# Turning the experts' input tiles on VectorE instead of TensorE, with x loaded in four 32-partition transfers

## The chip, the core and the metric

The kernel runs on one NeuronCore of one Trainium2 chip. The core has five engines with queues of their own: TensorE (PE in the profile, its weight loads apart as PEld), VectorE (DVE), ScalarE (ACT), GpSimd (POOL) and SyncE (SP), which here only starts transfers. They meet through semaphores. 16 DMA engines move data between DRAM and the on-chip memory SBUF; TensorE writes to PSUM, which VectorE and ScalarE can read and write. The metric is the device time of one execution in microseconds, the median over runs; lower is better.

## The reference

A perceiver-like block in three stages, each added to its input (x is 32 x 64 tokens of 512 numbers). Stage 3 is the one that is touched:

```python
x = x + xattn(layernorm(x), ctx_1024, ...)      # attention against 1601 context rows per batch entry
x = x + recurrence(layernorm(x), ...)           # 64 sequential steps, gated, then layernorm and Wo
x = x + ffn(layernorm(x), gate_w, gate_up_proj, down_proj)

# ffn: a mixture of 8 experts, top 2 of each token
routing_weights = softmax(hidden @ gate_w.T); topk_weights, topk_indices = top_k(routing_weights, 2)
gate_up = einsum('th,ehq->teq', hidden, gate_up_proj); gate, up = split(gate_up, 2)
expert_outputs = einsum('teq,eqh->teh', silu(gate) * up, down_proj)
out = sum(expert_outputs * routed[:, :, None], axis=1)
```

There are 2048 tokens, 8 experts, 512 features in and out and 512 hidden features per expert. The reference computes every expert for every token and weights by the routing; only the two chosen ones count.

## The kernel before, in words

Stages 1 and 2 take the first 900 us. During stage 2 each normalised token row is scattered by GpSimd to the DRAM tensor `routed_x`, into the regions of its two experts. At the end of stage 2 VectorE computes a plan (lines 1881 to 1908): `cnt`, tokens per expert; `nt`, tiles of 128 rows per expert; `te`, the tile at which each expert ends; and three tables with one entry per tile, `row_i` (first row in `routed_x`), `slot_i` (which of 3 weight slots) and `part_i` (which weight parts must have come).

Stage 3 (`experts`) then walks over 39 tiles, a number fixed in the program: enough for any routing, so the last tiles may hold no token. One tile t is 128 rows of one expert:

- SP loads the rows into `f_xt`, two buffers (line 2026).
- PE turns them with four 128x128 transposes against the identity into the PSUM bank `f_TX` (`turn_x`, line 2128), so that features lie on partitions.
- ACT rounds `f_TX` to `xH` (line 2192), DVE computes the rest `xL` = `f_TX` - `xH` (`low_x`, line 2231). Numbers are split in a high and a low part, and each product is three matmuls: high x high, high x low weight, low x high.
- PE does the products G (gate) and U (up), 12 matmuls each, into `f_G` and `f_U`.
- ACT takes silu of G (`sg`, line 2202); DVE multiplies by U to `f_h` (`gate`, line 2245).
- PE turns h into `f_TH` (`turn_h`, line 2136), ACT and DVE split it (`take_h`, `low_h`, line 2237), PE does the down product into `f_Dn` (12 matmuls), DVE copies it to `f_yt` (`take_y`, line 2251), SP stores it to `routed_y` (line 2031).

The order is written out by hand, staggered over tiles. On PE one turn of the loop is: G of tile t, turn_h of t-1, U of t, turn_x of t+1, down of t-1. On DVE: low_h of t-1, gate of t, low_x of t+1, take_y of t-1. On ACT: silu of t, take_h of t-1, take_x of t+1. On SP: load of t+2 once `f_TX` of t was written, store of t-1.

GpSimd prepares the weights of experts 1 to 7 (a cast and a subtraction per part, lines 2077 and 2059) and loads experts 3 to 7 when a slot is free (line 1950); DVE does the first expert's low parts (`low_first`, line 2225). Then GpSimd gathers, for each token, the first of its two result rows from `routed_y` once all but the last expert's tiles are stored, and the second once all experts' tiles are stored (lines 2092 to 2115), and adds part of them; DVE adds the others after its last tile (lines 2356 and 2364), and SP and ACT store the output.

Of the kernel before, what the change touches and what calls it, by code (L numbers as in the profile page):

```python
# [5 lines left out]
F32 = mybir.dt.float32  # L6
# [5 lines left out]
ALU = mybir.AluOpType  # L12
# [3 lines left out]
P = 128  # L16
# [1227 lines left out]
def recurrence(nc, sh, ident, x1, u_d, c_d, rw, rt, ex):  # L1244
# [6 lines left out]
    with ExitStack() as stack:  # L1251
# [452 lines left out]
        def _(dve):  # L1704
# [167 lines left out]
            def plan_constants():  # L1872
# [10 lines left out]
                                   step_no[:, None, :].to_broadcast([P, E, TILES]), ALU.is_gt))  # L1883
            then(dve.tensor_reduce(nt[:], more[:], axis=AX.X, op=ALU.add))

            then(dve.tensor_tensor(upto[:], low[:], nt[:, None, :].to_broadcast([P, E, E]), ALU.mult))
# [32 lines left out]
class Experts:  # L1919
# [28 lines left out]
    def load(self, eng, e, part):  # L1948
        s = e % self.SLOTS
        eng.dma_start(self.low[:, s, part].bitcast(F32), self.sources[part][e].rearrange("(c p) f -> p c f", p=P)  # L1950
                      ).then_inc(self.w_in[s] if e < self.SLOTS else self.w_next[part], 16)


def experts(nc, sh, ident, ex, rt, out):
# [7 lines left out]
    with ExitStack() as stack:  # L1962
        def sb(name, shape, dt=F32):
            return stack.enter_context(nc.sbuf_tensor(name, shape, dt))
# [6 lines left out]

        xt = [sb(f"f_xt{s}", [P, D]) for s in range(2)]
        high = ex.high
# [47 lines left out]
        def _(sp):  # L2021
            last_row = rt.rows - P

            def load(t, s):
                r = entry(sp, rt.row_i, t, 0, last_row)
                sp.dma_start(xt[s][:], rt.x_rows[bass.ds(r, P), :]).then_inc(x_in[s], 16)

# [94 lines left out]
        def _(pe):  # L2122
            def turn_x(t, s, n):
                pe.wait_ge(x_in[s], 16 * n)
                if later(t, 1):
                    pe.wait_ge(xL_ready, t)
                for c in range(C):
                    last = pe.transpose(TX[:, c * P:(c + 1) * P], xt[s][:, c * P:(c + 1) * P], ident[:])  # L2128
                last.then_inc(x_full, 1)

            def turn_h(t):
# [23 lines left out]

            def body(t, s, n):
                slot = entry(pe, rt.slot_i, t, 0, SLOTS - 1)
                parts = entry(pe, rt.part_i, t, 0, PARTS * (E - 1))
                pe.wait_ge(xL_ready, t + 1)
                pe.wait_ge(w_parts, pe.snap(parts + GATE + 1))  # L2160
                if later(t, 1):
                    pe.wait_ge(sg_ready, t)
                product(G, xH[s], xL[s], slot, GATE).then_inc(g_full, 1)
                if later(t, 1):
                    turn_h(t - 1)
                if not later(t, 1):
                    turn_x(t + 1, 1 - s, n)
                pe.wait_ge(w_parts, pe.snap(parts + UP + 1))
                product(U, xH[s], xL[s], slot, UP).then_inc(u_full, 1)
                if later(t, 1) and n is not None:  # L2170
                    turn_x(t + 1, 1 - s, n)
                if later(t, 1):
                    down(t - 1)

            pe.sem_inc(tile_done, 1)
            turn_x(0, 0, 1)
            body(0, 0, 1)
            with pe.Fori(0, TILES // 2 - 1) as i:
                body(2 * i + 1, 1, i + 2)
                body(2 * i + 2, 0, i + 2)  # L2180
            body(TILES - 2, 1, (TILES + 1) // 2)
            body(TILES - 1, 0, None)
            turn_h(TILES - 1)
# [36 lines left out]
        def _(dve):  # L2220
            def low_first(e, part):
# [3 lines left out]
                dve.tensor_tensor(raw, raw.bitcast(F32), high[:, e, part].bitcast(F32), ALU.subtract).then_inc(w_parts, 1)  # L2225

            def low_x(t, s):
                dve.wait_ge(xH_ready, t + 1)
                if later(t, 2):
                    dve.wait_ge(u_full, t - 1)  # L2230
                dve.tensor_tensor(xL[s][:], TX[:].rearrange("p (c i) -> p c i", c=C), xH[s][:].bitcast(F32),  # L2231
                                  ALU.subtract).then_inc(xL_ready, 1)
# [19 lines left out]

            def body(t, s, stored, more):
                if later(t, 1):
                    low_h(t - 1)
                else:
                    low_x(t + 1, 1 - s)
                    token_places()
                gate(t)
                if not later(t, 1):  # L2260
                    token_weights()
                if later(t, 1) and more:
                    low_x(t + 1, 1 - s)
                if later(t, 1):
                    take_y(t - 1, 1 - s, stored)
# [65 lines left out]

            low_first(0, GATE)
            low_first(0, UP)
            low_x(0, 0)
            low_first(0, DOWN)
            stored_counts()
            rank_weights()
            body(0, 0, 0, True)
            body(1, 1, 0, True)
            body(2, 0, 0, True)  # L2340
            body(3, 1, 1, True)
            body(4, 0, 1, True)
            with dve.Fori(2, TILES // 2 - 1) as i:
                body(2 * i + 1, 1, i, True)
                body(2 * i + 2, 0, i, True)
            body(TILES - 2, 1, TILES // 2 - 1, True)
            body(TILES - 1, 0, TILES // 2 - 1, False)
            low_h(TILES - 1)
# [68 lines left out]
```

## Time and profile before

| what | value |
|---|---|
| median of 3 runs | 1295.41 us (1295.37 to 1298.61) |
| span of the profiled execution, first to last instruction | 1291.8 us |
| PE busy | 1199.7 us (93%) |
| DVE busy | 724.5 us (56%) |
| ACT busy | 451.4 us (35%) |
| POOL busy | 592.5 us (46%) |
| mean granted TensorE clock over the span | 0.975 |

The profile lists one execution; its own time is given as the span, and the runs' times stand 3.6 us above it (1295.41 - 1291.8). Times in the trace count from the span's start; the experts' stage begins at about 906 us. A busy PE says little by itself, since matmuls overlap; what counts is which wait ends last at each place.

### The profile page before, as it was taken

What the parts mean: (1) busy time and instruction counts of PE and PEld (TensorE: products, weight loads), DVE (VectorE), ACT (ScalarE), POOL (GpSimd) and SP (SyncE); (2) the same over time, 40 slices, a digit from 0 to 9 for tenths busy, and PEclk for the clock granted to TensorE, in tenths of its full rate; (3) what the DMA queues carried; (4) which work ended last, traced back from release to release, by engine and by line L of the source; (5) the groups of instructions that cost most, each with busy time, mean ns of one, the idle gap of its engine ahead of it and who ended that gap; (6) DMA issues with size and microseconds to landing.
All of it is one profiled execution on the core that took longest, in us unless ns stands there. A gap on an engine that the chain in (4) does not pass through costs nothing. (4 is left out here: it accounts for less than half of the span.)

```text
span 1291.8 us, 29814 instructions
## 1 busy us (share of the span) xinstructions
PE 1199.7 (93%) x10484; PEld 737.6 (57%) x10485; DVE 724.5 (56%) x1508; ACT 451.4 (35%) x1006; POOL 592.5 (46%) x641
## 2 busy tenths in 40 slices
PE   2899999999999999999989699996799999999993
PEld 1344444444444444444457477774688888888882
DVE  5555567655557755556379768887532232323235
ACT  3443445443445543445146234443112121111110
POOL 1113333223333222333059578886396665521972
PEclk9999999999999999999999799997899999999997
DMA  9645665455676555667365567642124344412556
GB/s 332 242 165 185 229 236 204 159 186 169 224 236 218 165 181 168 210 221 225 118 222 147 172 168 242 203 136 107 50 81 166 118 154 155 153 58 75 156 159 187
DMA packets 110308, 225.50 MB, mean 175 GB/s; under 512 B 10104, under 2 KB 46584, under 8 KB 106144
## 3 DMA queue, kind: packets, MB, share of 16 engines
q1 hardware_dynamic: 94032, 181.32, 42.2%
q0 software_dynamic: 10288, 33.57, 7.7%
q10 hardware_dynamic: 5920, 9.72, 2.4%
q8 instruction: 42, 0.69, 0.2%
q14 instruction: 26, 0.21, 0.1%
HBM read 178.95 MB, written 45.61 MB: 174 GB/s over the span
## 5 line engine op out<-in xcount | busy, mean ns | idle before, releaser
L340 POOL TENSOR_TENSOR wb<-wb,w 128x512 f32<-128x512 f32 x120 | 149.4, 1278 | 328.5 <-ACT wb L526 328.5
L410 PE MATMUL S<-ctxT,x 32*64 32x416 f32 (+1 forms) x4096 | 185.4, 511 | 13.3 <-DVE ctxT L666 13.3
L410 PEld LDWEIGHTS S<-ctxT,x 32*64 32x64 f32 x4096 | 108.9, 133 | 91.1 <-issue 44.0
L648 DVE STREAM_TRANSPOSE ctxT<-ctx_one 128x1024 f32<-128x1024 f32 (+1 forms) x128 | 115.0, 947 | 23.4 <-DMA ctx_one<-in_ctx_dram 23.3
L445 PE MATMUL O<-ctx_one,probsT 128*64 128x512 f32 (+1 forms) x448 | 110.4, 608 | 0.0
L540 ACT ACTIVATE x<-S,w2R,w3R 128x128 f32<-128x128 f32 x256 | 93.6, 492 | 19.2 <-PE S L401 19.2
L2059 POOL TENSOR_TENSOR w_low<-w_low,w_high 128x2048 fp32r<-128x2048 f32 x21 | 96.8, 4611 | 1.7
L2237 DVE TENSOR_TENSOR f_hL<-f_TH,f_hH 128x512 fp32r<-128x512 f32 x39 | 27.0, 692 | 116.8 <-ACT f_hH L2197 116.8
L2202 ACT ACTIVATE sg<-f_G 128x512 f32<-128x512 f32 x39 | 23.3, 598 | 194.3 <-PE f_G L2144 194.3
L526 ACT ACTIVATE wb<-w,hcb 128x512 f32<-128x512 f32 x120 | 77.6, 746 | 0.0
L1522 PE MATMUL Pb<-w_high 128*32 128x128 f32 x2016 | 69.8, 280 | 6.4 <-DVE w_high L1813 6.3
L592 ACT ACTIVATE ctxT<-S,nmx 128x768 f32<-128x768 f32 (+1 forms) x64 | 37.2, 593 | 104.8 <-DVE nmx L679 104.8
L673 DVE TENSOR_REDUCE mx<-S 128x1 f32<-128x832 f32 x16 | 16.4, 1025 | 91.9 <-PE S L410 91.9
L2142 PE MATMUL f_Dn<-w_high,f_hH 128*128 x156 | 64.8, 415 | 1.9 <-DVE f_hL L2237 1.6
L634 DVE BATCH_NORM_STATS2 stats<-x_sb 128x6 f32<-128x512 f32 x16 | 11.1, 692 | 96.3 <-DMA x_sb<-in_x_dram 96.3
L425 PE MATMUL Y<-wb,hcT 128*64 128x512 f32 x256 | 64.7, 605 | 0.0
L2142 PE MATMUL f_U<-w_high,f_xH 128*128 x156 | 64.3, 412 | 0.0
L1522 PEld LDWEIGHTS Pb<-w_high 128*32 128x32 f32 x2016 | 52.3, 111 | 20.7 <-DVE w_high L1813 17.3
L2142 PE MATMUL f_G<-w_high,f_xH 128*128 x156 | 61.6, 395 | 1.6 <-DVE f_xL L2231 1.6
L417 PE MATMUL Y<-w,f 128*128 128x512 f32 x128 | 61.8, 606 | 0.0
L519 ACT ACTIVATE tok_rows<-x_sb,nr,rstd 128x512 f32<-128x512 f32 x16 | 13.0, 813 | 139.0 <-POOL nr L333 139.0
L2144 PE MATMUL f_G<-w_high,f_xL 128*128 x156 | 61.5, 394 | 0.0
(294 smaller groups left out, 2582.5 us busy)
## 6 DMA issues: line engine op xcount, KB each, us to landing
ctx_one<-in_ctx_dram SPq DMA_DIRECT2D x64, 512.0 KB, 4.6
x<-in_ctx_dram SPq DMA_DIRECT2D x16, 1536.0 KB, 9.5
ctx_two<-in_ctx_dram SPq DMA_DIRECT2D x16, 1536.0 KB
ctx_one<-in_ctx_dram SPq DMA_DIRECT2D x64, 256.0 KB, 5.3
w_low<-_L_ffn_gate_up_proj_dram POOLq DMA_DIRECT2D x10, 1024.0 KB, 7.8
f_xt<-routed_x SPq DMA_DIRECT2D x39, 256.0 KB, 2.7
routed_y<-f_yt SPq DMA_DIRECT2D x39, 256.0 KB, 2.0
routed_y<-zero SPq DMA_DIRECT2D x24, 256.0 KB, 10.4
```

The costliest lines, as they stand in the source:

```text
L340: pool.tensor_tensor(wb[:, slot, b], wb[:, slot, b], w0[:, c], ALU.add).then_inc(wb_ready, 1)
L410: last = pe.matmul(S[64 * b:64 * b + 64, a, 0:tiles * Q], qr[a * Q:(a + 1) * Q, k, 64 * b:64 * b + 64], ctxT[a * Q:(a + 1) * Q, 0:tiles, b ...
L417: last = pe.matmul(Y[:], lhsT[:, c, :], w12[:, w + c, :], start=False, stop=(w > 0 and c == C - 1))
L425: last = pe.matmul(Y[64 * b:64 * b + 64, :], hcT[s][:, c, 64 * b:64 * b + 64], wb[:, c % 2, b, :], start=c == 0, stop=False)
L445: last = pe.matmul(O[64 * b:64 * b + 64, :], probsT[0:rows, n, 64 * b:64 * b + 64], src[0:rows, i, :], start=(n == 0), stop=(n == JT - 1))
L526: act.activation(wb[:, c % 2, b], w3[:, c], ACT.Copy, scale=hcb[:, c, b:b + 1]).then_inc(wb_step, 1)
L540: act.activation(qr[:, k, :], S[:, e, c * P:(c + 1) * P], ACT.Identity, scale=w3R[:, k:k + 1], bias=w2R[:, k:k + 1]).then_inc(q_ready, 1)
L648: return dve.transpose(ctxT[:, pos:pos + n, b], src[:, i:i + n, :].rearrange("p t (k r) -> p t k r", r=Q))
L1522: last = pe.matmul(Pb[o * B:(o + 1) * B, 0:P], src[:, c, prev, :], WrT[:, c, o * P:(o + 1) * P], start=(c == 0), stop=(c == C - 1))
L2059: pool.tensor_tensor(low, low.bitcast(F32), high[:, e % SLOTS, part].bitcast(F32), ALU.subtract).then_inc(w_parts, 1)
L2142: pe.matmul(bank[:], aH[:, c, :], high[:, slot, part, c, :], start=(c == 0), stop=False)
L2144: last = pe.matmul(bank[:], aL[:, c, :], high[:, slot, part, c, :], start=False, stop=(c == C - 1))
```

## The change

The load of x becomes four transfers. Transfer q brings the feature quarter q of all 128 rows into the partitions 32q to 32q+31: partition 32q+j holds rows j, 32+j, 64+j and 96+j, 128 numbers (512 bytes) each. VectorE then transposes 32x32 blocks: of each row piece it reads every fourth number, and writes to `f_TX`. The result has features on partitions, but in another order: partition p holds features 4p to 4p+3. The gate and up weights are loaded in the same order, (p c) instead of (c p). The down weights keep theirs. PE's transposes of x are gone. The plan has one more instruction, which raises `nt` to at least 1.

```diff
@@ -1882,6 +1882,7 @@
             then(dve.tensor_reduce(nt[:], more[:], axis=AX.X, op=ALU.add))
+            then(dve.tensor_scalar(nt[:], nt[:], 1.0, None, ALU.max))
 
@@ -1947,7 +1948,8 @@
     def load(self, eng, e, part):
         s = e % self.SLOTS
-        eng.dma_start(self.low[:, s, part].bitcast(F32), self.sources[part][e].rearrange("(c p) f -> p c f", p=P)
+        layout = "(c p) f -> p c f" if part == self.PARTS - 1 else "(p c) f -> p c f"
+        eng.dma_start(self.low[:, s, part].bitcast(F32), self.sources[part][e].rearrange(layout, p=P)
...
-        xt = [sb(f"f_xt{s}", [P, D]) for s in range(2)]
+        xz = [sb(f"f_xz{s}", [P, QUADS, P]) for s in range(2)]
...
                 r = entry(sp, rt.row_i, t, 0, last_row)
-                sp.dma_start(xt[s][:], rt.x_rows[bass.ds(r, P), :]).then_inc(x_in[s], 16)
+                for q in range(QUADS):
+                    part = rt.x_rows[bass.ds(r, P), q * P:(q + 1) * P].rearrange("(a j) e -> j a e", a=QUADS)
+                    sp.dma_start(xz[s][q * Q:(q + 1) * Q], part).then_inc(x_in[s], 16)
...
-            def turn_x(t, s, n):
-                pe.wait_ge(x_in[s], 16 * n)
-                if later(t, 1):
-                    pe.wait_ge(xL_ready, t)
-                for c in range(C):
-                    last = pe.transpose(TX[:, c * P:(c + 1) * P], xt[s][:, c * P:(c + 1) * P], ident[:])
-                last.then_inc(x_full, 1)
...
-                if not later(t, 1):
-                    turn_x(t + 1, 1 - s, n)
                 pe.wait_ge(w_parts, pe.snap(parts + UP + 1))
                 product(U, xH[s], xL[s], slot, UP).then_inc(u_full, 1)
-                if later(t, 1) and n is not None:
-                    turn_x(t + 1, 1 - s, n)
                 if later(t, 1):
                     down(t - 1)
...
+            def turn_x(t, s, loads):
+
+                dve.wait_ge(x_in[s], 16 * QUADS * loads)
+                dve.transpose(TX[:].rearrange("p (c a j) -> p a c j", c=C, a=QUADS),
+                              xz[s][:].rearrange("p a (r c) -> p a c r", c=C)).then_inc(x_full, 1)
+
...
                 if later(t, 1):
                     low_h(t - 1)
                 else:
+                    turn_x(t + 1, 1 - s, loads)
                     low_x(t + 1, 1 - s)
                     token_places()
+                if later(t, 1) and loads is not None:
+                    turn_x(t + 1, 1 - s, loads)
                 gate(t)
...
             low_first(0, GATE)
+            turn_x(0, 0, 1)
             low_first(0, UP)
             low_x(0, 0)
             low_first(0, DOWN)
```

Three places of the order. First VectorE's queue at the start of the stage, before: the first expert's three low parts (`w_low`) with the first tile's `xL` between them.

```order
L2219 UNCONDITIONAL_BRANCH
L2225 TENSOR_TENSOR w_low<-w_low,w_high 128x2048 x2
L2231 TENSOR_TENSOR f_xL<-f_TX,f_xH 128x512
L2225 TENSOR_TENSOR w_low<-w_low,w_high 128x2048
L2291 TENSOR_SCALAR c_stored<-te_i 128x2
```

The same place after:

```order
L2210 UNCONDITIONAL_BRANCH
L2216 TENSOR_TENSOR w_low<-w_low,w_high 128x2048
L2221 STREAM_TRANSPOSE f_TX<-f_xz 128x4x4x32
L2216 TENSOR_TENSOR w_low<-w_low,w_high 128x2048
L2228 TENSOR_TENSOR f_xL<-f_TX,f_xH 128x512
L2216 TENSOR_TENSOR w_low<-w_low,w_high 128x2048
```

The transposition of the first tile stands between the gate part's and the up part's subtraction, and `xL` behind the latter.

Second, VectorE's queue in the loop (one turn and the start of the next), before:

```order
L2237 TENSOR_TENSOR f_hL<-f_TH,f_hH 128x512
L2245 TENSOR_TENSOR f_h<-f_U,sg 128x512
L2231 TENSOR_TENSOR f_xL<-f_TX,f_xH 128x512
L2251 COPY f_yt<-f_Dn 128x512
L2237 TENSOR_TENSOR f_hL<-f_TH,f_hH 128x512
```

After:

```order
L2234 TENSOR_TENSOR f_hL<-f_TH,f_hH 128x512
L2221 STREAM_TRANSPOSE f_TX<-f_xz 128x4x4x32
L2242 TENSOR_TENSOR f_h<-f_U,sg 128x512
L2228 TENSOR_TENSOR f_xL<-f_TX,f_xH 128x512
L2248 COPY f_yt<-f_Dn 128x512
L2234 TENSOR_TENSOR f_hL<-f_TH,f_hH 128x512
```

The transposition of tile t+1 stands behind `hL` of t-1 and ahead of the product with U of t.

Third, TensorE's queue in the loop between the last matmul of U and the first of Dn, before (TENSOR_LOAD reads a table entry into a register):

```order
L2144 MATMUL f_U<-w_high,f_xL 128x512
L2124 ISA
L2128 MATMUL f_TX<-ident,f_xt 128x128 x4
L2018 ISA
L2018 TENSOR_LOAD slot_i
L2018 ISA x2
L2018 REGISTER_ALU
L2018 TENSOR_LOAD part_i
L2018 ISA x2
L2150 REGISTER_ALU
L2142 ISA
L2142 MATMUL f_Dn<-w_high,f_hH 128x512
```

After:

```order
L2140 MATMUL f_U<-w_high,f_xL 128x512
L2020 ISA
L2020 TENSOR_LOAD slot_i
L2020 ISA x2
L2020 REGISTER_ALU
L2020 TENSOR_LOAD part_i
L2020 ISA x2
L2146 REGISTER_ALU
L2138 ISA
L2138 MATMUL f_Dn<-w_high,f_hH 128x512
```

The four transposes and the wait for the load ahead of them are gone; the two table reads are where they were.

## Rows read from the trace of the kernel before

**Rows 1.** Stretches: length, busy us of PE, PEld, DVE, ACT, POOL; clock, DMA, GB/s

```profile
1103.50:1112.62 9.12, 9.12 (x45) 7.54 (x44) 2.77 (x4) 1.66 (x3) 0.00 (x0) 1.00 0.20 58
...
913.00:917.00 4.00, 3.98 (x9) 3.13 (x10) 3.90 (x10) 0.00 (x0) 0.00 (x0) 0.50 0.18 66
```

**Rows 2.** Chain that ended last, in the loop: start us, us, what

```profile
1109.37 0.23 PE f_U L2144
1109.60 0.44 PE f_TX L2128 x4
```

**Rows 3.** Stretch to the last used tile's result, line 2128 alone: PE, PEld, clock

```profile
913.00:1231.50 318.50, 20.92 (x140) 17.29 (x140) 0.99 0.36 118
```

**Rows 4.** Timeline of one turn of the loop: start us, us, engine, line, what

```profile
1107.62 0.69 DVE L2237 TENSOR_TENSOR f_hL<-f_TH,f_hH 128x512 fp32r<-128x512 f32 x1 [3.22 <-ACT f_hH L2197]
...
1109.63 0.69 DVE L2245 TENSOR_TENSOR f_h<-f_U,sg 128x512 f32<-128x512 f32 x1 [1.32 <-PE f_U L2144]
...
1110.69 0.69 DVE L2231 TENSOR_TENSOR f_xL<-f_TX,f_xH 128x512 fp32r<-128x512 f32 x1 [0.36 <-ACT f_xH L2192]
...
1112.64 0.39 PE L2142 MATMUL f_G<-w_high,f_xH 128*128 x1
...
1115.03 0.34 SPq L2026 DMA_DIRECT2D f_xt<-routed_x  x1
```

**Rows 5.** DVE's transposes by form: count, busy us, mean ns, idle before

```profile
L648 DVE STREAM_TRANSPOSE ctxT<-ctx_one 128x512 f32<-128x512 f32 x64 | 40.9, 679 | 10.8 <-DMA ctx_one<-in_ctx_dram 10.7
...
L1813 DVE STREAM_TRANSPOSE w_high<-w_high 128x128 f32<-128x128 f32 x64 | 19.9, 312 | 2.2
```

**Rows 6.** TensorE's queue reads tables, 1108 to 1113.4 us: ns min/median/max, first and last

```profile
L2018 PEldq TENSOR_LOAD <-slot_i x1: 302/302/302, 1109.5 to 1109.5; - x1
...
L2018 PEldq TENSOR_LOAD <-part_i x1: 301/301/301, 1110.2 to 1110.2; - x1
```

**Rows 7.** Timeline of the stage's start, plan and first tile

```profile
899.52 0.22 DVE L1886 TENSOR_TENSOR upto<-low,nt 128x64 f32<-128x64 f32 x1
...
906.63 4.49 DVE L2225 TENSOR_TENSOR w_low<-w_low,w_high 128x2048 fp32r<-128x2048 f32 x2 [2.31 <-PEq L1251]
...
912.09 0.69 DVE L2231 TENSOR_TENSOR f_xL<-f_TX,f_xH 128x512 fp32r<-128x512 f32 x1 [0.96 <-ACT f_xH L2192]
...
913.02 0.79 PE L2142 MATMUL f_G<-w_high,f_xH 128*128 x1 [1.59 <-DVE f_xL L2231]
```

**Rows 8.** The same start in the chain that ended last

```profile
907.58 2.69 DMA f_xt<-routed_x
910.31 1.13 PE f_TX L2128 x4
```

**Rows 9.** Transfers by line over the span: count, KB each, median us to landing

```profile
routed_x<-zero SPq DMA_DIRECT2D x15, 256.0 KB, 4.4
...
out_dram<-x SPq DMA_DIRECT2D x24, 64.0 KB, 1.9
```

**Rows 10.** Transfers issued from 1112 to 1123 us, while weights load

```profile
w_low<-in_L_ffn_down_proj_dram POOLq DMA_DIRECT2D x1, 1024.0 KB, 11.0
...
f_xt<-routed_x SPq DMA_DIRECT2D x1, 256.0 KB, 7.6
```

**Rows 11.** Timeline of POOL's gathers and of SP's output stores

```profile
1189.67 1.02 POOL L2092 DMA_INDIRECT w_high<-routed_y,c_place  x1 [50.04 <-DMA routed_y<-f_yt]
...
1229.49 0.99 POOL L2092 DMA_INDIRECT w_high<-routed_y,c_place  x1
...
1235.24 0.95 POOL L2092 DMA_INDIRECT w_high<-routed_y,c_place  x1 [4.76 <-DMA routed_y<-f_yt]
...
1275.80 12.97 SPq L2014 DMA_DIRECT2D out_dram<-x  x24
```

**Rows 12.** The chain that ended last, from the last used tile's store on

```profile
1232.36 2.04 DMA routed_y<-f_yt
...
1275.03 2.74 DVE x L2364 x4
```

More of the change, by code:

```diff
@@ L2154, in down, with body @@
                 product(Dn, hH, hL, slot, DOWN).then_inc(tile_done, 1)
-            def body(t, s, n):
+            def body(t, s):
                 slot = entry(pe, rt.slot_i, t, 0, SLOTS - 1)
@@ L2175, in _ @@
             pe.sem_inc(tile_done, 1)
-            turn_x(0, 0, 1)
-            body(0, 0, 1)
+            body(0, 0)
             with pe.Fori(0, TILES // 2 - 1) as i:
[L2179 to L2182, printed above, removed]
+                body(2 * i + 1, 1)
+                body(2 * i + 2, 0)
+            body(TILES - 2, 1)
+            body(TILES - 1, 0)
             turn_h(TILES - 1)
@@ L2251, in take_y, with body @@
                 dve.tensor_copy(yt[s][:], Dn[:]).then_inc(y_ready, 1)
-            def body(t, s, stored, more):
+            def body(t, s, stored, loads):
                 if later(t, 1):
@@ L2261, in body @@
                     token_weights()
-                if later(t, 1) and more:
+                if later(t, 1) and loads is not None:
                     low_x(t + 1, 1 - s)
@@ L2337, in _ @@
             rank_weights()
[L2338 to L2342, printed above, removed]
+            body(0, 0, 0, 1)
+            body(1, 1, 0, 2)
+            body(2, 0, 0, 2)
+            body(3, 1, 1, 3)
+            body(4, 0, 1, 3)
             with dve.Fori(2, TILES // 2 - 1) as i:
[L2344 to L2347, printed above, removed]
+                body(2 * i + 1, 1, i, i + 2)
+                body(2 * i + 2, 0, i, i + 2)
+            body(TILES - 2, 1, TILES // 2 - 1, TILES // 2 + 1)
+            body(TILES - 1, 0, TILES // 2 - 1, None)
             low_h(TILES - 1)
```

## The prediction

> **What bounds the kernel now.** I read the stretches first, then the chain that ended last, then the timeline of one turn of the loop, and last the two ends of the stage. In a turn of the experts' loop, 9.12 us for one tile, TensorE is busy all 9.12 us at full clock; VectorE works 2.77 us of it and ScalarE 1.66 [rows 1]. The chain there is TensorE alone, and the four transposes of x stand in it with 0.44 us [rows 2]. So what leaves TensorE's queue in the loop shortens it, as long as nothing else becomes late. The loop does not end the kernel, though. From the moment the last used tile's result is stored, the chain runs over GpSimd's second round of gathers and VectorE's last additions [rows 12], while TensorE still works on tiles without tokens. GpSimd had waited 4.76 us for that store [rows 11]. The gain is therefore counted up to that store, not up to the last tile, and it has to pass through GpSimd.
>
> **TensorE's part.** Line 2128 ran 140 times between the first product and the last used tile's result [rows 3]: 35 tiles of four. Each tile gives back 0.44 us [rows 2], in sum 35 x 0.44 = 15.4 us. A second way: 36 matmuls at the chain's 0.23 us are 8.28 of the 9.12 us, which leaves 0.84 for two sets of four (x and h), 0.42 each and 14.7 us in sum. The busy time of line 2128, 20.92 us, overlaps the neighbouring matmuls and is the most that could come back. I take 15.4, since the chain counts nothing twice, and keep 14.7 and 20.9 as ends.
>
> The Trainium skill (VectorE: DVE Perf Modes, "Rules for kernel authors") says to transpose 128x128 on TensorE whenever the result may go to PSUM, as it does here; its section "The three transpose paths" puts one at 390 ns on TensorE and 311 ns on VectorE. The trace agrees for VectorE (312 ns [rows 5]) and not for TensorE, where four in the pipeline take 0.44 us. By the page's figure the loop would gain 35 x 4 x 0.39 = 54.6 us, an estimate that gives some 1243 us.
>
> Nothing holds the gap open. After U, TensorE's queue reads two table entries before Dn's first matmul; the like pair ahead of G is read at 1109.5 and 1110.2 us, and G begins at 1112.64, 2.4 us behind the second [rows 4, 6], so the queue runs that far ahead and the reads stay hidden. `hL`, which Dn needs, ends at 1107.62 + 0.69 = 1108.31, 1.1 us before U is done (about 1109.4, the product with U waits for it until 1109.63 [rows 4]).
>
> **VectorE's part in the loop.** The trace has no transpose from strided data into PSUM. The nearest row is the SBUF one of the same size, 679 ns [rows 5]; I take 0.68. Below, 0.31 (a quarter of the size) is a floor. Above, reading every fourth number may cost up to four times as much, 2.72 us. It stands behind `hL` (ends 1108.31) and ahead of the product with U (begins 1109.63): a gap of 1.32 us, so at 0.68 it costs nothing. What is queued behind it are that product, `xL` of the next tile and the copy of Dn; TensorE's next G waits for `xL`. Without the transposes G would begin at 1112.64 - 0.44 = 1112.20. From the end of the transposition to `xL`'s end lie two VectorE operations, 0.03 + 0.66 + 0.69 = 1.38 us (0.66 a pitch back to back, estimated from 0.69 each), and 0.24 more to the matmul (912.78 to 913.02 [rows 7]). So the transposition may last until 1112.20 - 0.24 - 1.38 = 1110.58, that is 2.25 us, before TensorE waits. VectorE's load per turn rises from 2.77 to 3.45 us of 8.68.
>
> **The loads.** SP issues five transfers a tile instead of two; at 12.97 / 24 = 0.54 us each [rows 11] the four of x take 2.2 us. SP has time: a turn is 8.68 us. The load issued at 1115.03 [rows 4] is for the tile whose transposition comes two turns after the one at 1109.60, thus after 1126 us. The last quarter goes out 1.6 us later, at 1116.7, and has 9.5 us, 11 with VectorE's slack. Undisturbed that is plenty; while an expert's weights load, x took 7.6 us and the weights 11.0 [rows 10], and quarters of smaller pieces could be as late as the weights' own end, about 1126. Five experts load like this; 0 to 1 us each is the bound, and I take 0.
>
> **The start.** Here the change costs. The plan gets one operation of 8 columns, and its neighbour of 64 columns takes 0.22 us [rows 7], so 0.2 us, which moves everything behind it. Before, VectorE did the gate and up subtractions (4.49 us, 2.25 each) while x came, and `xL` followed ScalarE's rounding at once [rows 7, 8]. Now: the first quarter goes out at 907.58 + 0.2 = 907.8, the fourth three issues of 0.54 later at 909.4. A 64 KB transfer lands in 1.9 us, the 256 KB load in 2.69, and 256 KB in pieces of 512 bytes (the zero rows) in 4.4 [rows 8, 9]. The fourth quarter has landed at 911.3, 912.1 or 913.8; I take 2.3 us, 911.7, between the first two. Then the transposition 0.68, the up subtraction 2.25 (it now stands ahead of `xL` and outlasts ScalarE's 0.6 us), `xL` 0.69 and 0.24 to the matmul: 911.7 + 3.86 = 915.6 against 913.02 [rows 7]. That is 2.6 us late, from 2.1 to 4.6 at the ends. TensorE's four transposes at the start, 1.13 us [rows 8], are already out of this sum. The first product runs at the lower clock level for its first 4 us (0.50 of full, 1.2 GHz [rows 1]); TensorE's idle time before it was long already, so I leave that as it is, with 1 us either way.
>
> **The end.** GpSimd's first round of gathers runs from 1189.67 to 1229.49 + 0.99 = 1230.48, 40.8 us; the second begins 45.6 us after the first [rows 11]. That is five tiles, which shrink by 5 x 0.44 = 2.2 us. Of GpSimd's wait of 4.76 us some 2.5 us are left once its own two count reads (0.7 us each, estimated from the spacing of TensorE's reads [rows 6]) and the 0.84 us from landing to issue (1235.24 less 1234.40, [rows 11, 12]) are taken off; 2.2 fit, with 0.3 to spare. VectorE's last additions begin at 1275.03 and move with the gathers.
>
> **Sum.** -15.4 + 2.6 = -12.8 us. The profiled span goes from 1291.8 to 1279.0; the runs lie 3.6 us above the span (1295.41 less 1291.8), so 1282.6 us.
>
> **Rivals.**
> 1. The gain is eaten in part. GpSimd's first round outlasts the shorter tiles (0.3 us of room; a round 5% slower, 2 us, costs 1.7), x lands late under the weights (up to 5 us), the start costs 4.6. For it: these margins are thin. Against: each alone leaves most. With two of the three, -15.4 + 4.6 + 3 = -7.8: 1287.6, from 1285 to 1291.
> 2. TensorE does not close the gap: the two table reads or another wait come to light where the transposes stood, and the loop stays at 9.12. Against: rows 6. Then only the start is left, +2.6: 1298.
> 3. The other side: the strided transposition is slow and takes the place of the transposes. Place: VectorE, between `hL` and the product with U. It decides from 2.25 us on; at 2.25 + 0.37 = 2.6 us the waits of 34 turns (12.8 us) eat the whole gain. At four times the row, 2.72 us, G waits 0.47 a turn, 16 us, and the first transposition adds 2.0: -15.4 + 16.0 + 4.6 = +5.2, 1300.6 us. For it: nothing in the trace shows such a read. Against: 3.3 times the row before it costs anything. The skill's rule above would then be right in effect.
> 4. The raised `nt` adds tiles: only if an expert had no token, 8.7 us each before the store. Against: 2 x 2048 rows over 8 experts are 4 tiles on average. I give it no chance.
>
> **How the numbers follow.** Forecast 69%, with a range of its own from 1281.1 (15.4 against 2.1, and 1 us of clock) to 1286.3 (14.7 against 4.6, and 1 us). Rival 1: 17%. Rival 2: 6%. Rival 3: 8%. The measurement tells a change from none beyond about 0.3%, 3.9 us: below 1291.5 is faster, above 1299.3 slower. Forecast and rival 1 are faster, 86%; rival 2, and a sliver of rival 3, 7% the same; the rest of rival 3, 7% slower. The range must leave out no more than 2 in 10: 1279.5 to 1289.5 holds the forecast, a part of the way to the far end of 20.9 (1276.7) and most of rival 1.
>
> **What would show it.** In the changed profile: no transposes of x on TensorE, a turn of 8.68 us with TensorE busy throughout; a VectorE transposition of 0.6 to 0.8 us that ends before U does; no wait of G for `xL` after the first tile; the first G at 915 to 918; GpSimd's wait before its second round shrunk from 4.76 to about 2.5 us, still put down to the store. The prediction is wrong if G waits for `xL` in every turn (rival 3), if a turn stays near 9.1 us (rival 2), or if GpSimd's second round begins with no wait.

## The result, and the profile after

The changed kernel takes 1281.18 us (median of 4 runs, 1280.72 to 1283.24), beside 1296.12 us for the kernel before in the same series: a ratio of 0.9889, 95% interval 0.9877 to 0.9901. The forecast was 1282.6 us. The profiled execution took 1280.72 us, with a span of 1279.0 us, the very span that was forecast. That it came out to the tenth is partly luck, as the four stretches of the span show. They are cut at the stage's first subtraction of weights, the first product G and VectorE's copy of the last used tile's result.

| stretch, us | before | after | difference | forecast |
|---|---|---|---|---|
| start of the span to the first subtraction | 906.63 | 908.61 | +1.98 | +0.2 |
| from there to the first G | 6.39 | 8.51 | +2.12 | +2.4 |
| first G to the last used tile's copy | 318.47 | 302.74 | -15.73 | -15.4 |
| that copy to the end | 60.31 | 59.14 | -1.17 | 0 |
| span | 1291.8 | 1279.0 | -12.8 | -12.8 |

The stretches of the changed kernel first (length, busy us of PE, PEld, DVE, ACT, POOL, then the granted clock, the DMA share and GB/s): the beginning of the first G, and one turn of the loop from G to G, which answer to [rows 1].

```profile
917.00:921.00 4.00, 3.88 (x9) 3.12 (x10) 3.90 (x10) 0.00 (x0) 0.00 (x0) 0.50 0.09 26
...
1107.31:1115.94 8.63, 8.63 (x41) 7.15 (x40) 3.67 (x5) 1.67 (x3) 3.55 (x4) 1.00 0.74 251
```

A turn has gone from 9.12 to 8.63 us (8.68 forecast) with TensorE still busy throughout. VectorE's share rose by 0.90 us, more than the 0.68 that was added for it. The timeline of VectorE in that turn (start us, us, operation, and in brackets the idle time before it and what ended it) answers to [rows 4]:

```profile
1111.34 0.69 DVE L2234 TENSOR_TENSOR f_hL<-f_TH,f_hH 128x512 fp32r<-128x512 f32 x1 [3.04 <-ACT f_hH L2188]
1111.94 1.09 DVE L2221 STREAM_TRANSPOSE f_TX<-f_xz 128x512 f32<-128x512 f32 x1
1113.42 0.69 DVE L2242 TENSOR_TENSOR f_h<-f_U,sg 128x512 f32<-128x512 f32 x1 [0.39 <-PE f_U L2140]
1114.03 0.68 DVE L2228 TENSOR_TENSOR f_xL<-f_TX,f_xH 128x512 fp32r<-128x512 f32 x1
```

The transposition takes 1.09 us and fills most of the gap behind `hL`; the product with U still waits for U, but for 0.39 us where it waited for 1.32. The views of what TensorE and VectorE waited for over the whole span (us in total, times, longest) say the same:

```profile
PE f_G L2138 <- DVE f_xL L2228: 17.0, 1, 17.0
DVE f_h L2242 <- PE f_U L2140: 12.7, 33, 1.4
DVE f_TX L2221 <- DMA f_xz<-routed_x: 5.8, 6, 2.1
```

In this view G waits for `xL` once, at the start. The third row is the loads: six times the transposition waited for its data, 2.1 us at the start and five times in the loop, each time 13 to 14 us after the first of an expert's weights was requested. A small part of this reaches TensorE, in waits too short for the view, and shows in the length of the turns. Between the first turn and the last, all others take 8.63 to 8.65 us from G to G, but those at the two latest loads and right behind them take 8.71 and 8.77, 8.90 and 8.78, some 0.6 us more in all.

The timeline of the start answers to [rows 7, 8]:

```profile
908.61 2.29 DVE L2216 TENSOR_TENSOR w_low<-w_low,w_high 128x2048 fp32r<-128x2048 f32 x1 [2.17 <-PEq L1251]
913.01 1.09 DVE L2221 STREAM_TRANSPOSE f_TX<-f_xz 128x512 f32<-128x512 f32 x1 [2.11 <-DMA f_xz<-routed_x]
914.01 2.27 DVE L2216 TENSOR_TENSOR w_low<-w_low,w_high 128x2048 fp32r<-128x2048 f32 x1
916.20 0.67 DVE L2228 TENSOR_TENSOR f_xL<-f_TX,f_xH 128x512 fp32r<-128x512 f32 x1
917.12 0.79 PE L2138 MATMUL f_G<-w_high,f_xH 128*128 x1 [17.03 <-DVE f_xL L2228]
```

VectorE idles for 2.11 us between its first two operations while x lands, and then does the up subtraction with TensorE waiting. The end, from GpSimd's timeline, answers to [rows 11]:

```profile
1220.45 0.99 POOL L2096 DMA_INDIRECT w_high<-routed_y,c_place  x1 [0.15 <-issue]
1223.65 0.95 POOL L2096 DMA_INDIRECT w_high<-routed_y,c_place  x1 [2.21 <-DMA routed_y<-f_yt]
```

and from the chain that ended last, to [rows 12]:

```profile
1219.86 0.70 DVE f_yt L2248
...
1220.73 2.06 DMA routed_y<-f_yt
```

GpSimd's second round still begins on the store, with 2.21 us of its wait left of 4.76.

### The profile page after: what moved, and what is told of

Its sections match the earlier page's. It is cut to its first block and busy times, and to the rows that moved or that the text cites. A ratio compares the mean times of both kernels' runs of the same rounds, so it can differ in the third digit from the quotient of the medians.

```text
span 1279.0 us, 29853 instructions
## 1 busy us (share of the span) xinstructions
PE 1183.1 (93%) x10328; PEld 724.2 (57%) x10329; DVE 761.8 (60%) x1548; ACT 451.9 (35%) x1006; POOL 593.3 (46%) x641
## 5 line engine op out<-in xcount | busy, mean ns | idle before, releaser
L2138 PE MATMUL f_Dn<-w_high,f_hH 128*128 x156 | 60.8, 390 | 1.6 <-DVE f_hL L2234 1.6
L2081 POOL CAST w_high<-w_low 128x2048 fp32r<-128x2048 f32 x21 | 39.9, 1898 | 47.9 <-DVE c_weight L2330 25.7
```

Source lines behind the costliest of these rows:

```text
L2138: pe.matmul(bank[:], aH[:, c, :], high[:, slot, part, c, :], start=(c == 0), stop=False)
```

## The experiments

Each is an edit of the changed kernel. Where the start is timed, S is the moment of the first weight subtraction, so that what lies ahead of the stage drops out. The letters of theories are those of the quoted expectations.

**What the four transposes were worth.** TensorE does four transposes of the identity into an unread bank, behind U in every tile.

```diff
                 product(U, xH[s], xL[s], slot, UP).then_inc(u_full, 1)
+                for c in range(C):
+                    pe.transpose(W[:, c * P:(c + 1) * P], ident[:], ident[:])
```

> The changed kernel with four 128x128 transposes of the identity put back on TensorE behind U of every tile, into a PSUM bank that nobody reads; nothing waits for them. Theory A (the gain is TensorE's time of the four transposes): a turn of the loop grows from 8.63 to 9.1 us, 35 turns up to the last used tile, so 0.44 to 0.47 us each: 15.4 to 16.5 us more, 1296 to 1298 us. Rival B (the transposes were covered by other waits, and the gain came from the new order on VectorE or from the loads): within 3 us of 1281.

1297.63 us, ratio 1.0011 (1.0000 to 1.0021) to the kernel before: the gain is gone. The chain that ended last has the four in each turn at the price that [rows 2] has for the four that were taken out:

```profile
1251.12 0.44 PE f_W L2166 x4
```

A turn takes 9.13 us again, and from the first G to the last used tile's copy it is 318.96 us, against 318.47 in the kernel before and 302.74 in the changed one. (The last additions follow TensorE's last, empty tiles in this run, not the gathers; behind that copy it takes 59.88 us, no more than the 60.31 of before.) So theory A holds: the gain is room in TensorE's queue, and the rest of the change brought no part of it.

**How much VectorE may take.** The transposition is done twice, or three times, the extra ones into unread banks.

```diff
                 dve.wait_ge(x_in[s], 16 * QUADS * loads)
+                for w in range(1):    # 2 in turn_thrice
+                    dve.transpose((W, W2)[w][:].rearrange("p (c a j) -> p a c j", c=C, a=QUADS),
+                                  xz[s][:].rearrange("p a (r c) -> p a c r", c=C))
```

> VectorE does each transposition of x twice, the first time into a PSUM bank that nobody reads. Theory A (VectorE has room: by the changed kernel's trace the transposition may end 1.3 us later before G waits for xL; one takes 1.09): no wait of G in the loop, only the start is 1.0 us later: 1282 us. Rival C (VectorE's added time is on the path in every turn): 35 x 1.0 = 35 us more, 1316 us.

> Three times, the first two into two PSUM banks that nobody reads. Theory A (room of 1.3 us, 2.1 added): G waits 0.7 us for xL in each of 34 turns, 25 us, and the start is 2.1 us later: 1308 us, a turn of 9.3 to 9.4 us, slower than the kernel before. Rival C (all of it on the path): 70 us more, 1351. Rival D (xL never limits): 1283.

Twice: 1286.06 us, ratio 0.9915 (0.9891 to 0.9939). Three times: 1314.34 us, ratio 1.0138 (1.0116 to 1.0160), slower than before. What TensorE waited for, first with two and then with three transpositions:

```profile
PE f_G L2140 <- DVE f_xL L2233: 20.7, 3, 18.0
```

```profile
PE f_G L2140 <- DVE f_xL L2233: 42.3, 39, 19.0
```

With two, some 2.1 us (the rows further down), this view has G waiting in two turns of the loop only; with three, in all 38, and the time is 6 us above the 1308 expected. VectorE's timeline of one turn with three, and TensorE's at the beginning of two turns:

```profile
1106.09 2.09 DVE L2224 STREAM_TRANSPOSE f_W<-f_xz 128x512 f32<-128x512 f32 x2
1108.09 1.06 DVE L2226 STREAM_TRANSPOSE f_TX<-f_xz 128x512 f32<-128x512 f32 x1
```

```profile
938.98 0.49 PE L2140 MATMUL f_G<-w_high,f_xH 128*128 x1 [0.81 <-DVE f_xL L2233]
...
1234.68 0.49 PE L2140 MATMUL f_G<-w_high,f_xH 128*128 x1 [0.56 <-DVE f_xL L2233]
```

The three take 1108.09 + 1.06 - 1106.09 = 3.06 us. Between the two G lie 31 turns, 9.54 us each, 0.90 more than the 8.64 of the changed kernel. So a transposition may last some 3.06 - 0.90 = 2.16 us before a turn grows, an estimate; the forecast had 2.25. (The waits of the view, 0.61 us a turn, are less than a turn loses: a wait is counted from the modelled end of the matmul before, 0.39 us long at a pitch of 0.23, and the first matmul behind it takes 0.49.) A slow transposition can thus turn the gain into a loss, as rival 3 had it, and 1.09 us keeps well clear of that.

The two-fold run is 4 us dearer than the 1282 expected, in which the 1 us for the second copy at the start was already counted. Those 4 us come where loads are late: from the first G to the last used tile's copy it takes 306.97 us, 4.2 more than in the changed kernel. VectorE's and TensorE's timelines in one such turn,

```profile
1011.33 1.14 DVE L2224 STREAM_TRANSPOSE f_W<-f_xz 128x512 f32<-128x512 f32 x1 [1.71 <-DMA f_xz<-routed_x]
1012.37 1.07 DVE L2226 STREAM_TRANSPOSE f_TX<-f_xz 128x512 f32<-128x512 f32 x1
...
1014.10 0.69 DVE L2233 TENSOR_TENSOR f_xL<-f_TX,f_xH 128x512 fp32r<-128x512 f32 x1
```

```profile
1015.13 0.49 PE L2140 MATMUL f_G<-w_high,f_xH 128*128 x1 [1.44 <-DVE f_xL L2233]
```

The load is late there as in the changed kernel (1.71 us, against up to 1.35), but the second copy has used up the slack that hid it, and G waits for 1.44 us. The turn takes 10.25 us, 1.61 more than the others, so of the late load and the two copies 1.71 + 2.11 - 1.61 = 2.21 us were free: the same limit by another way. One transposition of 1.09 leaves 1.1 us of slack where the expectations took 1.3; 0.2 us in each of 34 turns, 6.8 us, is about what the three-fold run was above its expectation.

**Why 1.09 and not 0.68.** The same operation reads 32 neighbouring numbers where it read every fourth. It pairs features with the wrong weights, so only its time is of use.

```diff
-                              xz[s][:].rearrange("p a (r c) -> p a c r", c=C))
+                              xz[s][:].rearrange("p a (c r) -> p a c r", c=C))
```

> The transposition reads its 32 numbers next to each other instead of every fourth; the features then stand in another order than the weights' rows, so the sums are of other pairs, the amount of work is the same. Theory S (the read of every fourth number is what makes a transposition 1.09 us instead of the 0.68 that the trace before shows from SBUF to SBUF): 0.68 us. Theory P (the write to PSUM makes it): 1.09 us stays. The time of the kernel within 1 us of the changed one in both cases.

The view of the operations on the tile `f_TX` (duration in ns: least, median, most), of the changed kernel and of this one:

```profile
L2221 DVE STREAM_TRANSPOSE f_TX<-f_xz x39: 1083/1091/1145, 913.0 to 1241.6; 128x512 f32<-128x512 f32 x39
```

```profile
L2221 DVE STREAM_TRANSPOSE f_TX<-f_xz x39: 715/718/728, 913.7 to 1240.3; 128x512 f32<-128x512 f32 x39
```

The strided read costs 0.37 us; what is left above the 0.68 of [rows 5], which went to SBUF, is 0.04. So theory S holds. The one execution took 1279.26 us, 1.9 less than the changed kernel, where 1 was expected at most. Behind S its profile is 2.0 us shorter: 0.2 of it at the start, 1.0 in the first turn, where half clock ended 3.2 us behind the first G and not 5.3, and 0.6 in the turns with late loads, none of which is longer than the others here. In the other turns the 0.37 had been hidden.

**The scatter of the whole.** The changed kernel was run once more, and profiled.

> The changed kernel once more, as the measure for the three beside it and for what the earlier stages add: 1281 us, a start of 8.5 us from VectorE's first subtraction of the stage to the first G. Theory E (the 2 us by which the changed kernel's profile was late at the stage's begin are scatter between executions): the stage begins between 906 and 910. Rival F (the new order of the weight loads costs it in the stage before): always 908 or later, while the kernel before begins at about 906.5.

1280.64 us, ratio 0.9886 (0.9869 to 0.9902). The stage began at 906.93 us in this profile, 0.30 after that of the kernel before, not 1.98; over the ten profiles up to x_first_warm (below) it began anywhere from 906.34 to 910.14. Ahead of it the two kernels differ in two things only: the plan's operation of 0.17 us, and the order in which the first three experts' gate and up weights are loaded. In the first profile 1.95 of the 1.98 us were already there when the first of these loads was issued, at 736.77 us against 734.82 before. So rival F falls, and theory E holds.

The other stretches of this profile are 8.52 us to the first G, 303.76 to the last used tile's copy and 59.49 behind it. The 1.0 us more in the loop than in the first profile are 0.3 in the first turn, of which more ran at half clock, and 0.7 in the turns with late loads. In one of these G did wait for `xL`; VectorE's and TensorE's timelines:

```profile
1008.14 1.13 DVE L2221 STREAM_TRANSPOSE f_TX<-f_xz 128x512 f32<-128x512 f32 x1 [1.76 <-DMA f_xz<-routed_x]
```

```profile
1010.96 0.49 PE L2138 MATMUL f_G<-w_high,f_xH 128*128 x1 [0.51 <-DVE f_xL L2228]
```

**The order of the start.** The up subtraction goes into the time in which x is on its way.

```diff
             low_first(0, GATE)
-            turn_x(0, 0, 1)
             low_first(0, UP)
+            turn_x(0, 0, 1)
             low_x(0, 0)
```

> Only the start differs: VectorE subtracts the gate and up parts first and transposes the first tile then, as x has come by. Theory G (the up subtraction ahead of xL is what the start costs): from the first subtraction to the first G 7.1 us instead of 8.5, 1.4 us gained, 1279.8. Rival H (x's landing or the clock sets the start): 8.5 stays, 1281.

From S to the first G it takes 7.15 us instead of 8.51, and 1279.11 us in all, ratio 0.9877 (0.9861 to 0.9894). VectorE's timeline has no wait for x left:

```profile
908.61 4.49 DVE L2216 TENSOR_TENSOR w_low<-w_low,w_high 128x2048 fp32r<-128x2048 f32 x2 [2.18 <-PEq L1251]
913.08 1.09 DVE L2221 STREAM_TRANSPOSE f_TX<-f_xz 128x512 f32<-128x512 f32 x1
```

The 1.36 us show in the stretch; in the time, the two intervals overlap.

**Six attempts at the rest of the start.** x_first_act takes the gate subtraction, the transposition and `xL` first, then the up subtraction, and issues two of the first tile's four loads from ScalarE's queue. x_first_warm adds three products of 128x512 fp32 (six records) into an unread bank ahead of the first G.

```diff
+            load_quads(act, 0, 0, range(2, QUADS))   # SP: range(0, 2)
...
             turn_x(0, 0, 1)
-            low_first(0, UP)
             low_x(0, 0)
+            low_first(0, UP)
...
+            for _ in range(3):                       # x_first_warm
+                pe.matmul(W[:], ident[:], rt.x2[:, 0, :], start=True, stop=True)
             body(0, 0)
```

> At the start VectorE does the gate subtraction, the transposition, xL, and then the up subtraction; two of the first tile's four transfers are issued by ScalarE's queue beside SP's two, so the last goes out about 1 us earlier. Theory G: the first G 6.2 us behind the first subtraction, 2.3 us gained, 1279 us. Rival H: 8.5 stays.

> The same with three 128x512 float32 matmuls on TensorE ahead of the first G, into a PSUM bank that nobody reads. Theory W (the clock is at its lower level in the first G because TensorE stood idle before; the changed kernel's first G takes 5.28 us to the start of U, 12 matmuls at 0.43): G takes 2.8 to 4 us, 1 to 2.5 us gained against the kernel without these matmuls, 1277 us. Rival X (the clock does not rise before G, or the three matmuls end late): no gain or up to 2 us lost.

x_first_act: 1279.16 us, S to first G 6.35 us; G begins 0.8 us sooner than in the reordered start above (1279.11 us), and the time is the same. x_first_warm: 1282.51 us; its first G took 2.86 us, all at full clock, and yet it is 3 us slower. The second G, in TensorE's timelines of the two:

```profile
921.58 0.49 PE L2141 MATMUL f_G<-w_high,f_xH 128*128 x1 [1.15 <-DVE f_xL L2232]
```

```profile
923.93 0.79 PE L2142 MATMUL f_G<-w_high,f_xH 128*128 x1 [3.14 <-DVE f_xL L2235]
```

The second tile's `xL` stands behind two subtractions and the small operations on the routing weights, and TensorE came to it sooner only to wait longer; after 3.14 us of idling it ran at half clock again. So in x_second_early and x_second_warm the second `xL` goes ahead of these (the lines shown are against x_first_act and x_first_warm):

```diff
             low_first(0, UP)
-            low_first(0, DOWN)
-            stored_counts()
-            rank_weights()
...
                 else:
+                    dve.wait_ge(xL_ready, 1)
                     turn_x(t + 1, 1 - s, loads)
                     low_x(t + 1, 1 - s)
+                    low_first(0, DOWN)
+                    stored_counts()
+                    rank_weights()
                     token_places()
```

> x_first_act with VectorE's queue at the start ordered anew: gate subtraction, transposition, xL, up subtraction, then the second tile's transposition and xL, and only behind them the down subtraction and the small operations on the routing weights. Theory M (the second product waited 1.15 us because these operations stood ahead of its xL): from the stage's begin to the first G stays 6.3 to 6.6 us, the second G waits under 0.3 us, the span is about 1 us below x_first_act's for the same begin of the stage (1275 us), the time some 1278. Rival N (the second tile's transfers themselves are late, or ScalarE's rounding): the second G still waits 1 us or more, the span stays near 1276 and the time near 1279. Rival D (the down subtraction, now later, is needed sooner than I think): the first Dn waits for the low part of the down weights.

> The same with three 128x512 fp32 products into an unread bank ahead of the first G. Theory M: the first G takes 2.9 us instead of some 4 to 5, the second G, which comes that much sooner, waits under 1 us (x_first_warm 3.14 us), no matmul behind it falls back to half clock, and the span is 1 to 2 us below x_second_early's for the same begin of the stage: 1273 to 1275. Rival N: the second tile's x cannot be there by then; the second G waits 1.5 us or more, the gain of the clock is given back, and the span is that of x_second_early or above.

1282.51 and 1281.89 us: no better. Theory M was right about the second G, which no longer waits, but not about the time: in both runs the first transposition of h waits instead, which none of the theories had, as TensorE's timeline of x_second_early shows:

```profile
927.55 0.34 PE L2135 MATMUL f_TH<-ident,f_h 128*128 128x128 f32 x1 [3.09 <-DVE f_h L2246]
```

The same work now stands ahead of `h`. x_spread therefore moved the small operations into the next three turns and dropped GpSimd's wait for the weights, which would have held it up (the lines shown are against x_second_warm; those that leave the first turn are left out).

```diff
             pool.wait_ge(w_parts, PARTS)
-            pool.wait_ge(weights_made, 2)
...
                     take_y(t - 1, 1 - s, stored)
+                # turn 1: stored_counts, rank_weights; 2: token_places; 3: token_weights
```

> x_second_warm with the small operations on the routing weights and places taken out of the first tile's turn and put into VectorE's idle stretches of the next three turns, behind the copies of Dn, a third in each; GpSimd no longer waits for the weights before the second expert. Theory V (at the start VectorE's queue is the bound: three subtractions of 2.3 us and some 6 us of small operations, which delayed the second G or the first transposition of h wherever they stood): the first G begins 6.3 to 6.6 us after the stage's begin and takes 2.9 us, the second G and the first transposition of h wait under 0.3 us each, no matmul behind falls to half clock, and from the stage's begin to the span's end it takes some 366.5 us (the changed kernel 370.4, x_first_act 369.8, both x_second kernels 371 to 372): span 1273 to 1275, time 1275 to 1277. Rival Q (the small operations delay something wherever they stand; in the next turns xL or hL): PE waits of 0.5 us or more for them in the second to fourth turn, and the stretch stays at 369 us or more. Rival P (GpSimd's earlier start collides with VectorE): VectorE's operations from 922 to 950 us grow by a fifth or more.

1295.57 us, ratio 1.0007: all of the gain is gone. VectorE's timeline, and under it GpSimd's, of the second turn:

```profile
930.00 4.59 DVE L2308 TENSOR_SCALAR c_stored<-c_stored 128x2 int32<-128x2 int32 x1
934.51 0.41 DVE L2312 TENSOR_TENSOR c_hot<-expert_no,top 128x256 f32<-128x256 f32 x1
...
936.99 0.42 DVE L2320 TENSOR_REDUCE c_part<-c_prod 128x32 f32<-128x256 f32 x1
...
937.60 3.76 DVE L2323 TENSOR_TENSOR c_part<-c_part,c_rs 128x32 f32<-128x32 f32 x1
...
943.67 0.69 DVE L2234 TENSOR_TENSOR f_xL<-f_TX,f_xH 128x512 fp32r<-128x512 f32 x1
```

```profile
929.96 4.61 POOL L2067 TENSOR_TENSOR w_low<-w_low,w_high 128x2048 fp32r<-128x2048 f32 x1
934.51 2.16 POOL L2084 CAST w_high<-w_low 128x2048 fp32r<-128x2048 f32 x1
936.75 4.55 POOL L2067 TENSOR_TENSOR w_low<-w_low,w_high 128x2048 fp32r<-128x2048 f32 x1
...
943.22 4.58 POOL L2067 TENSOR_TENSOR w_low<-w_low,w_high 128x2048 fp32r<-128x2048 f32 x1
```

An operation of two columns takes 4.59 us (0.17 in the changed kernel) and ends with GpSimd's subtraction; the next of that kind ends with the next subtraction. They ran one after the other, while the reduction and `xL` ran beside GpSimd in their usual time. `hL` came late, and Dn waited 7.56 and 4.35 us. This is rival P, far above the fifth that was written for it. The wait that had been dropped kept the two engines apart. x_fill puts the small operations into VectorE's idle moments of the start, all ahead of GpSimd's first operation, and keeps that wait; the products of x_first_warm stay (the lines shown are against that run).

```diff
             low_first(0, GATE)
+            rank_products()          # the first three operations of rank_weights
             turn_x(0, 0, 1)
+            rank_weights()           # the other three
             low_x(0, 0)
             low_first(0, UP)
-            low_first(0, DOWN)
-            stored_counts()
-            rank_weights()
```

In the first tile's turn VectorE then does the second transposition, the counts, the second `xL`, the places, the product with U and the down subtraction; in the second turn the last of the weights stand between `xL` and the copy of Dn.

> x_first_warm with VectorE's small operations put where its own queue was seen idle, and all of them still ahead of GpSimd's first subtraction: the products of the routing weights while the first x is on its way, their sums while ScalarE rounds x, the places ahead of the first product with U, the down subtraction behind that product, the last of the weights in the second turn behind xL. GpSimd waits for the weights as before. Theory V (the order at the start is what is left, and the small operations stay short as long as GpSimd is idle): every small operation takes 0.16 to 0.45 us again, the first G begins 6.3 to 6.8 us after the stage's begin, the second G and the first transposition of h wait under 0.4 us each, no matmul after the first G runs at half clock, and from the stage's begin to the span's end it takes 366 to 367.5 us (the changed kernel 370.4, start_order 369.3); the time is 1275 to 1277. Rival Q (something else at the start is late whatever the order: ScalarE's rounding of the second x, GpSimd's later weights): a PE wait of 1 us or more between the first and the fifth G, and 369 us or more.

1274.74 us (5 runs, 1274.19 to 1277.88), ratio 0.9848 (0.9834 to 0.9862) to the kernel before, and clear of the changed kernel's 0.9889 (0.9877 to 0.9901). TensorE's first G, VectorE's last small operation, and the stretches of the first two tiles:

```profile
913.71 0.49 PE L2142 MATMUL f_G<-w_high,f_xH 128*128 x1 [1.26 <-DVE f_xL L2235]
```

```profile
928.92 0.18 DVE L2344 TENSOR_REDUCE c_weight<-c_swapped 128x16 f32<-128x32 f32 x1
```

```profile
917.00:921.00 4.00, 4.00 (x19) 3.31 (x18) 2.98 (x12) 0.85 (x2) 0.00 (x0) 1.00 0.23 66
921.00:930.00 9.00, 9.00 (x44) 7.44 (x43) 7.86 (x18) 1.66 (x3) 0.77 (x1) 1.00 0.01 2
```

From S (907.39) to the first G it takes 6.32 us, TensorE is busy without a gap and at full clock from 917 to 930 us, and the small operations are short again. From S to the end of the span it is 365.6 us, against 370.4 in the changed kernel. Theory V holds, a little beyond its ranges (366 to 367.5 us, 1275 to 1277), and this version beats both the kernel before and the changed one.

## Why the forecast held, and where it did not

**TensorE's part** was right, and for the reason given: 15.73 us measured in the stretch against 15.4, 14.71 in the second profile, and all of it lost when the four transposes were put back. That 15.73 lies so near is in part a balance. A turn gave back 0.49 us, not the 0.44 of the chain's row, which would be 17.2 over 35 turns; the longer half clock at the first G (some 0.6) and the late loads (some 0.6) took most of the rest. The queue's table reads stayed hidden (rival 2 falls). The Trainium skill's rule (VectorE: DVE Perf Modes, "Rules for kernel authors") to transpose on TensorE when the result may go to PSUM did not hold for this kernel: TensorE is the bound and VectorE has a gap, and following the rule costs about 15 us. Nor did the 390 ns of that page, given there for bf16, hold for the fp32 transposes within TensorE's pipeline; by 0.44 us for four the forecast came out.

**VectorE's transposition** is the term that was mis-sized: 0.68 us taken, 1.09 measured. The step was to take the nearest row, which goes from SBUF to SBUF and reads its data in one piece; every fourth number costs 0.37 us more. It cost nothing in a turn whose load was in time, because the gap was 1.32 us, 0.23 more than needed. The threshold of rival 3 was right: 2.25 us forecast, 2.16 and 2.21 estimated from two runs.

**The loads**, taken at 0 with up to 1 us for each expert, cost some 0.6 us in all in the first profile and some 1.3 in the second. Five transpositions waited, 0.17 to 1.35 us in the first and up to 1.76 in the second, and what went beyond the 1.1 us of slack reached TensorE. In the two-fold run nearly all of it did. Rival 1 was right that they would be late.

**The start** was forecast at +2.6 us with the plan's operation, and +2.3 came. Two errors offset each other. x had landed 4.4 us after S, where 4.9 were taken, and the chain behind it took 4.11 us, where 3.86 were taken, since the transposition was longer. That the up subtraction would delay the first G was right, and the reordering, which took away 1.36 us, shows it. The clock was left as it was; the first G ran at half clock for 5.3 us instead of 4.0, and for 6 in the second profile. Where every matmul of G lasts 0.43 instead of 0.23 us, 1.3 us more of it cost some 0.6: inside the 1 us that was set aside.

**The end** followed the working: GpSimd waited 2.21 us for the store, 2.5 forecast. That the stretch behind the store became 1.17 us shorter was not foreseen. The chain has 0.67 of it in the landing of the last gather:

```profile
1268.45 6.49 DMA w_low<-routed_y,c_place
```

```profile
1256.88 5.82 DMA w_low<-routed_y,c_place
```

before and after. Why is not shown; over the profiles of all the changed versions this stretch takes 59.0 to 60.6 us, so the 60.31 of before may be scatter, which one profile of that kernel cannot tell.

**The sum.** The span's exactness is a balance: 1.8 us more than forecast ahead of the stage, and 1.2 less at the end, 0.3 less in the loop and 0.3 less at the start. The added 3.6 us between span and time were wrong: in every execution for which both are known the time is 1.7 to 2.6 us above the span. So the profile of the kernel before, with its span of 1291.8, shows an execution of some 1294 us, one of the shortest of that kernel (1293.7 to 1299.6 in all series), and its span was set against a median of 1295.41. As a change, -12.8 us was forecast, and the medians moved by -14.9, and by -14.3 when the changed kernel was run once more. From S to the end, where what lies ahead of the stage drops out, 385.2 us became 370.4, and 371.8 in the second profile: -14.8 and -13.4, with -13.0 forecast. The result lies 0.1 us inside the forecast's own range (from 1281.1), and 1.7 inside the whole one.

## What to carry to other kernels

Work that leaves the bounding engine pays its price in the chain, here 0.44 us a turn by the row and 0.49 measured, as long as the engine that takes it ends within its gap; measure that limit by doing the work twice and three times, and read it from the length of the turns, since the slack also hides late loads. Look at the first tiles by themselves: there the order of one queue set the time, and removing one wait only uncovered the next until the small operations were placed in the idle moments. Before dropping a wait between VectorE and GpSimd, ask whether it keeps the two apart.

## What was not expected of the hardware

A VectorE transposition of 128x512 fp32 in 32x32 blocks takes 0.72 us from contiguous SBUF into PSUM, and 1.09 us when it reads every fourth number.

While GpSimd runs a subtraction of 4.6 us from SBUF, VectorE's operations of a few columns wait until its end: 0.17 us became 4.59, 0.19 became 3.76. A reduction (0.42 us) and `xL`, which has one operand in PSUM (0.69 us), were not held up. The Trainium skill (SBUF — State Buffer, "Who interferes with whom") names a port pair that the two engines share and that one of them holds for a whole instruction, so that VectorE's copies, casts, scalar operations and those of two SBUF inputs can be held up, and reductions not. x_spread agrees for a scalar operation (4.59 us), a cast (4.28 where it took 0.17), an operation of two SBUF inputs (3.76) and the reduction.

After TensorE had stood idle, the first products ran at half clock (granted 0.50, 1.2 GHz) for 3.2 to 6 us in different kernels and profiles of the start: 4.0 before, 5.3 and 6 in the two profiles of the changed kernel, 3.2 in the reordered start. With six matmul records of unread products, 4.9 to 5.2 us of them, ahead of the first G it ran at full clock, but in x_first_warm a wait of 3.14 us behind it brought half clock back.
